# Moving a tile's down products between the gate and up projections, with the evictions and splits around them reordered

**Trace summary.** How to read it: one execution, slowest core, us unless ns; L and a number is a source line. 1 busy time by engine, 2 the same in 40 slices (tenths; PEclk the granted TensorE clock), 3 DMA queues, 4 the chain that set the end, 5 groups by cost and what they waited for, 6 DMA issues and landing times.

```text
span 1959.3 us, 22663 instructions
## 1 busy us (share of the span) xinstructions
PE 1737.0 (89%) x7616; PEld 1364.0 (70%) x7616; DVE 1225.0 (63%) x1916; ACT 668.7 (34%) x1195; POOL 756.2 (39%) x870
## 2 busy tenths in 40 slices
PE   6873989989898898989889798998989998989897
PEld 2332867767686776768777686776768777868686
DVE  4656574847648575674847657484765757575744
ACT  3442433242233423323242343324224333333332
POOL 2321344343344434334343344433434343334344
PEclk9996999989899998989989899998989999999999
DMA  7412210302121121211202121030212111111110
GB/s 218 138 65 76 76 54 33 113 28 81 49 91 60 38 96 34 86 54 54 98 22 92 38 103 54 33 118 22 89 41 75 54 60 54 54 54 54 55 43 22
DMA packets 78265, 131.32 MB, mean 67 GB/s; under 512 B 15667, under 2 KB 16190, under 8 KB 78150
## 3 DMA queue, kind: packets, MB, share of 16 engines
q1 hardware_dynamic: 78150, 129.88, 20.1%
HBM read 79.51 MB, written 50.34 MB: 66 GB/s over the span
## 4 chain that ended last, share of the span: by engine, by line
PE 56%; DVE 25%; issue 8%; ACT 6%; POOL 2%; SPq 1%; DMA 1%; DVEq 0%; POOLq 0%; ACTq 0%
PE gate_ps L1328 12%; PE up_ps L1328 11%; PE up_ps L1333 6%; PE gate_ps L1333 5%; PE y_ps L1350 5%; DVE y_acc L1035 5%; PE y_ps L1354 5%; DVE two L959 3%; PE bank L1266 3%; DVE ffn_x L1006 3%; DVE chan L933 3%; PE bank L1271 2%; DVE silu_up L1023 2%; PE bank L1296 1%; PE y_ps L1305 1%
## 5 line engine op out<-in xcount | busy, mean ns | idle before, releaser
L543 POOL TENSOR_TENSOR h<-silu_up,h 128x512 fp32r<-128x512 f32 x176 | 234.0, 1330 | 699.4 <-ACT h L710 699.4
L1328 PE MATMUL gate_ps<-ffn_x,gu_w 128*128 128x512 f32 x1408 | 380.1, 415 | 1.7 <-ACT ffn_x L696 1.7
L1035 DVE SCALAR_TENSOR_TENSOR y_acc<-y_ps,dn_scale,y_acc 128x512 f32<-128x512 f32 x480 | 328.8, 740 | 34.5 <-PE y_ps L1354 34.5
L1328 PE MATMUL up_ps<-ffn_x,gu_w 128*128 128x512 f32 x1408 | 347.9, 389 | 0.0
L1328 PEld LDWEIGHTS gate_ps<-ffn_x,gu_w 128*128 128x128 f32 x1408 | 281.8, 203 | 63.1 <-issue 2.1
L710 ACT ACTIVATE h<-silu_up 128x512 fp32r<-128x512 f32 x176 | 111.3, 632 | 561.8 <-DVE silu_up L1023 561.8
L1328 PEld LDWEIGHTS up_ps<-ffn_x,gu_w 128*128 128x128 f32 x1408 | 264.3, 188 | 55.2
L528 POOL TENSOR_TENSOR y_acc<-y_part,y_acc 128x512 f32<-128x512 f32 x160 | 211.1, 1319 | 236.4 <-ACT y_part L726 236.4
L1350 PE MATMUL y_ps<-h,dn_w 128*128 128x512 f32 x704 | 226.8, 437 | 82.9 <-DVE y_acc L1035 80.2
L1014 DVE SCALAR_TENSOR_TENSOR silu_up<-gate_ps,silu_up 128x512 f32<-128x512 f32 x176 | 120.9, 687 | 225.6 <-ACT silu_up L703 225.3
L1350 PEld LDWEIGHTS y_ps<-h,dn_w 128*128 128x128 f32 x704 | 130.8, 198 | 133.1 <-issue 88.9
(11 more groups left out here) (123 smaller groups left out, 2073.7 us busy)
## 6 DMA issues: line engine op xcount, KB each, us to landing
rows<-in_L_attn_u_dram SPq DMA_DIRECT2D x64, 256.0 KB, 5.8
ug_scratch<-ugo SPq DMA_DIRECT2D x64, 256.0 KB, 2.8
chan<-ug_scratch SPq DMA_DIRECT2D x64, 256.0 KB, 4.5
xb<-in_L_attn_u_dram SPq DMA_DIRECT2D x64, 256.0 KB, 3.7
xnew_scratch<-xb SPq DMA_DIRECT2D x64, 256.0 KB, 3.0
xb<-xnew_scratch SPq DMA_DIRECT2D x32, 256.0 KB, 2.6
two<-xnew_scratch SPq DMA_DIRECT2D x32, 256.0 KB, 3.3
out_dram<-xb SPq DMA_DIRECT2D x32, 256.0 KB, 2.0
```

The lines of the kernel that those rows point to most:

```text
L543: nc.gpsimd.tensor_tensor(H2[:, q % 2, :], S[:, q % 2, :], H1[:, q % 2, :].bitcast(F32), ALU.subtract).then_inc(S_["h2_ok"], 1)
L1035: nc.vector.scalar_tensor_tensor(out=acc[:, c_, :], in0=yps[c_][:, :], scalar=dscale[:, c_, i:i + 1], in1=acc[:, c_, :], op0=ALU.mult, op1 ...
L1328: nc.tensor.matmul(dst[:, :], w[:, k, col:col + P], X1[:, k, :], start=(k == 0 and w is W1), stop=False)
```

**Old kernel.**

| what | value |
|---|---|
| time, median of 3 | 1961.52 us (1961.17 to 1964.54) |
| profiled execution | 1961.03 us, span 1959.3 us |
| PE busy | 1737.0 us (89%) |
| DVE busy | 1225.0 us (63%) |
| POOL busy | 756.2 us (39%) |
| ACT busy | 668.7 us (34%) |
| mean granted TensorE clock | 0.940 |
| chain that ended last, by engine | PE 56%, DVE 25%, issue 8%, ACT 6% |

**Computes.**

```python
h = _layernorm(x) * (1 + ca) + sa
x = x + ga * attn(h)          # sigmoid gate, scan over the tokens, low-rank term from the mean
h = _layernorm(x) * (1 + cb) + sb
# ffn(h):
gate, up = split(h @ w_gu.T)             # w_gu: 2816 x 512, dequantised from 4 bits
y = (silu(gate) * up) @ w_down.T         # w_down: 512 x 1408
y = y / sqrt(mean(y * y) + 1e-6)
x = x + gb * y
```

**Modification.** On every engine the order of the work inside a tile changes; the arithmetic does not. On TensorE the down product of chunk i-1 goes from behind up i to between gate i and up i, for chunks 2 to 9; down 0 follows up 1, down 9 follows up 10, and down 10 goes behind gate 0 of the next tile. Two of the four hT2 transposes go ahead of up 9. VectorE and ScalarE share the eviction of down 0 (before, ScalarE's), and their evictions, the row normalisation, the X1 split and the evacuation of hT2 move to other places in their orders. GpSimd's additions and reciprocal roots follow.

```diff
--- before.py
+++ after.py
@@ -187,10 +187,10 @@
 
 
         def by_dve(n, i, c):
-            return 3 * (NCH - 1) * n + 3 * (i - 1) + c + 1
+            return (3 * NCH - 1) * n + (c + 1 if i == 0 else 3 * i + c)
 
         def by_act(n, i, c):
-            return (NCH + 3) * n + (c + 1 if i == 0 else 4 + i)
+            return (NCH + 1) * n + (c - 1 if i == 0 else 2 + i)
 
         def by_pool(n, i):
             return (NCH - 1) * n + i
@@ -569,28 +569,26 @@
             def step(n, with_a, with_p, with_next):
                 for i in range(NCH):
                     if i == 0 and n:
-                        add_part(n - 1, NCH - 2)
                         add_part(n - 1, NCH - 1)
-                    if i >= 3:
-                        add_part(n, i - 2)
-                    if with_next and i == 9:
-                        rstd_a(n + TPB + 1, 0)
-                        rstd_a(n + TPB + 1, 1)
                     if i == 1 and n:
                         for s in range(NSUB):
                             final(n - 1, s)
                         for s in range(NSUB):
                             add_out(n - 1, s)
-                    chunk_h2(n, i)
-                    if with_next and i == 9:
-                        rstd_a(n + TPB + 1, 2)
-                        rstd_a(n + TPB + 1, 3)
                     if with_a and i in (2, 3):
                         for e in (2 * i - 4, 2 * i - 3):
                             h_sum(n + TPB, e)
+                    if 2 <= i < NCH - 1:
+                        add_part(n, i - 1)
+                    chunk_h2(n, i)
+                    if i == NCH - 1:
+                        add_part(n, NCH - 2)
                     if with_p:
                         for s in {6: (0, 1), 7: (2,), 8: (3,)}.get(i, ()):
                             rstd_p(n + 1, s)
+                    if with_next and i in (7, 9):
+                        rstd_a(n + TPB + 1, i - 7)
+                        rstd_a(n + TPB + 1, i - 6)
 
             def h_sum(m, e):
 
@@ -612,7 +610,6 @@
             last = NB * TPB - 1
             for n in range(NB * TPB):
                 step(n, n + TPB <= last, n + 1 <= last, n + TPB + 1 <= last)
-            add_part(last, NCH - 2)
             add_part(last, NCH - 1)
             for s in range(NSUB):
                 final(last, s)
@@ -714,7 +711,7 @@
                 q = NCH * n + i
                 if i == 0:
                     act.wait_ge(S_["y_mm"], START + 4 * n)
-                    for c_ in range(DC):
+                    for c_ in (2, 3):
                         act.wait_ge(S_["d_mm"], 4 * q + c_ + 1)
                         nc.scalar.activation(acc[:, c_, :], yps[c_][:, :], ACT.Copy,
                                              scale=dscale[:, c_, 0:1]).then_inc(S_["acc_a"], 1)
@@ -822,24 +819,31 @@
             def step(n, j, with_a, with_p):
                 m, r = n + TPB, n + 1
                 for i in range(NCH):
+                    if i == 2:
+                        evict(n, 0)
+                        if with_a:
+                            split_h(m)
+                    chunk_sig(n, i)
                     if i == 0 and n:
-                        evict(n - 1, NCH - 2)
                         evict(n - 1, NCH - 1)
-                    if i >= 2:
-                        evict(n, i - 2)
-                    chunk_sig(n, i)
-                    if with_a and i == 1:
-                        x_block(m, 0, j, n)
-                        x_block(m, 1, j, n)
+                    if 2 <= i < NCH - 1:
+                        evict(n, i - 1)
                     if with_p and i == 5:
                         scan_mul(r, 2)
+                    if with_p and i == 9:
+                        h_evac(r, 0, (j + 1) % TPB)
+                        h_evac(r, 1, (j + 1) % TPB)
+                    if with_p and i == NCH - 1:
+                        for c_ in range(DC):
+                            split_x(r, c_, True)
                     chunk_h1(n, i)
+                    if i == NCH - 1:
+                        evict(n, NCH - 2)
                     if i == 0 and n:
                         final(n - 1)
-                    if with_a and i == 1:
-                        x_block(m, 2, j, n)
-                        x_block(m, 3, j, n)
-                        split_h(m)
+                    if with_a and i in (0, 1):
+                        x_block(m, 2 * i, j, n)
+                        x_block(m, 2 * i + 1, j, n)
                     if with_a and i in (2, 3):
                         for e in (2 * i - 4, 2 * i - 3):
                             gate_sig(m, e)
@@ -847,16 +851,12 @@
                         for e in {4: (0, 1), 5: (3,)}.get(i, ()):
                             scan_mul(r, e)
                         if i == 9:
-                            for c_ in range(DC):
-                                h_evac(r, c_, (j + 1) % TPB)
-                if with_p:
-                    for c_ in range(DC):
-                        split_x(r, c_, True)
+                            h_evac(r, 2, (j + 1) % TPB)
+                            h_evac(r, 3, (j + 1) % TPB)
 
             last = NB * TPB - 1
             for n in range(NB * TPB):
                 step(n, n % TPB, n + TPB <= last, n + 1 <= last)
-            evict(last, NCH - 2)
             evict(last, NCH - 1)
             final(last)
 
@@ -1026,10 +1026,17 @@
             def evict(n, i):
 
                 q = NCH * n + i
+                if i == 0:
+                    dve.wait_ge(S_["y_mm"], START + 4 * n)
+                    for c_ in (0, 1):
+                        dve.wait_ge(S_["d_mm"], 4 * q + c_ + 1)
+                        nc.vector.tensor_scalar(acc[:, c_, :], yps[c_][:, :], dscale[:, c_, 0:1], None,
+                                                ALU.mult).then_inc(S_["acc_v"], 1)
+                    return
                 for c_ in range(3):
                     dve.wait_ge(S_["d_mm"], 4 * q + c_ + 1)
-                    if i == 1:
-                        dve.wait_ge(S_["acc_a"], by_act(n, 0, c_))
+                    if i == 1 and c_ == 2:
+                        dve.wait_ge(S_["acc_a"], by_act(n, 0, 2))
                     else:
                         dve.wait_ge(S_["acc_v"], by_dve(n, i - 1, c_))
                     nc.vector.scalar_tensor_tensor(out=acc[:, c_, :], in0=yps[c_][:, :], scalar=dscale[:, c_, i:i + 1],
@@ -1167,26 +1174,21 @@
             def step(n, j, bt, with_a, with_p, with_next):
                 m, r = n + TPB, n + 1
                 for i in range(NCH):
+                    if i == 1 and n:
+                        for s in range(NSUB):
+                            final(n - 1, s)
+                    chunk_gs(n, i)
                     if i == 0 and n:
-                        evict(n - 1, NCH - 2)
                         evict(n - 1, NCH - 1)
-                    if i >= 3:
-                        evict(n, i - 2)
-                    if i == 1 and n:
-                        final(n - 1, 0)
-                        final(n - 1, 1)
-                    chunk_gs(n, i)
-                    if i == 1 and n:
-                        final(n - 1, 2)
-                        final(n - 1, 3)
                     if with_a and i == 2:
                         split_h(m)
+                    if 2 <= i < NCH - 1:
+                        evict(n, i - 1)
                     if with_p and i == 5:
                         scan(r, 2, (j + 1) % TPB)
-                        scan_tail(r, 1)
-                    if with_next and i == 9:
-                        norm_rows(m + 1, 0)
                     chunk_h(n, i)
+                    if i == 1:
+                        evict(n, 0)
                     if with_a and i in (2, 3):
                         for e in (2 * i - 4, 2 * i - 3):
                             gated(m, e, j)
@@ -1200,6 +1202,7 @@
                             scan(r, 1, (j + 1) % TPB)
                             scan_tail(r, 0)
                         if i == 5:
+                            scan_tail(r, 1)
                             scan(r, 3, (j + 1) % TPB)
                             scan_tail(r, 2)
                             scan_tail(r, 3)
@@ -1214,16 +1217,16 @@
                             add_x(r, 3)
                             norm_p(r, 2, after=3)
                             norm_p(r, 3)
-                    if with_next and i == 9:
-                        norm_rows(m + 1, 1)
+                    if with_next and i in (7, 9):
+                        norm_rows(m + 1, (i - 7) // 2)
                 if with_p:
                     for c_ in range(DC):
                         split_x(r, c_)
+                evict(n, NCH - 2)
 
             last = NB * TPB - 1
             for n in range(NB * TPB):
                 step(n, n % TPB, n // TPB, n + TPB <= last, n + 1 <= last, n + TPB + 1 <= last)
-            evict(last, NCH - 2)
             evict(last, NCH - 1)
             for s in range(NSUB):
```

(35 more changed lines are left out.)

**Predicted.** TensorE was taken to bound the main loop, losing time in a tile's last chunks. From 1961.5 us, 183 removed and 38 given back made 1817; about 1 us x 15 more at the next gate made 1802, range 1765 to 1850.

**Outcome.** The edit saved 8.4% of the run time.

| what | before | after |
|---|---|---|
| time, median | 1962.51 us (1961.17 to 1964.54, 4 runs) | 1798.45 us (1797.23 to 1800.85, 4 runs) |
| ratio | | 0.9165 (95% interval 0.9149 to 0.9181) |
| span of the profiled execution | 1959.3 us | 1795.4 us |
| TensorE busy | 1737.0 us | 1667.7 us |
| TensorE idle (span less busy) | 222.3 us | 127.7 us |

A forecast was written before the change was run, and what follows sets the result against it.

The forecast's parts named there:

- the two gaps at a tile's end: Before the transposes into the FFN input (4.53 us) and the last down product (5.15 us): about 13 us lost per full tile.
- The main cause: At a tile's end, down 9 and the next gate 0 cover the input split and VectorE's eviction, against the 5.15 us gap.
- The gap ahead of the hT2 transposes: Late in a tile: moving row normalisation behind its chunk's up eviction and two transposes ahead of up removes the 4.53 us stall.
- its rival: Chunks 7 to 9: normalised rows come too late, a gap over 10 us in each of 15 tiles, 1970 us; slower 0.04.
- The price at the boundary: After up 10: VectorE's work of about 7 us against 5 covered, a wait of 2 us x 15 = 30 us.
- The price elsewhere: Elsewhere in each tile: about 0.5 us given back, 8 us in the sum.
- 13 and 9 removed: At tile ends: 13 us at each of 12 full boundaries (156), about 9 at three without the attention part (27).
- the next gate's start: Behind the boundary, outside the stage counted: the next gate's slow start gives a further gain of about 1 us x 15.
- The slow four: Matmuls behind the gaps at a tile's end run slow, 2.45 us for four.

**Why the prediction was right.**

The forecast was 1802 us, and 1798.45 was measured. The direction, the main mechanism and the size held. That the number came within 4 us is in part luck: the sum drew the whole gain from the two gaps at a tile's end, about 160 us, but with the moves that close those gaps, and without the rest, the kernel gained 135.5 us. Some 28 us came with the rest, chiefly the placement between gate and up and the small moves around it, for which the sum has no term.

**The main cause: the last down product of a tile behind the next tile's gate.** Right. Before, TensorE waited 5.15 us in every tile for VectorE, which split the next input ahead of the eviction that freed the PSUM bank. With this part alone (down product 10 behind gate 0, and the X1 split and the evictions reordered for it) the kernel took 1849.44 us against 1962.06: 112.6 us, over two thirds of the gain, at 15 boundaries. TensorE's idle time fell by 78.2 us, 5.2 per boundary; its busy time fell by 38.4 us, mostly by the clock. The kernel before shows the price: behind each of the two long gaps of a full tile stands a stretch of matmuls at 0.50, the 1.2 GHz level (windows of TensorE: length, busy, clock, DMA share, GB/s):

```profile
860.88:867.70 6.82, 5.14 (x16) 0.50 0.01 2
877.94:884.76 6.82, 6.24 (x14) 0.50 0.00 0
```

Half of the 11.4 us of matmuls in them, 5.7 us, is an upper estimate of what the lower clock cost in a full tile; with the whole change TensorE is busy 5.3 us less there (100.12 against 105.37). The Trainium skill, on the page "TensorE: Matmul & The Clock Gate", section "HAM oscillation — how this bites in real kernels", tells of kernels in which recurring waits between bursts of matmuls send the clock back to its lower level each time. The traces agree for these two gaps, 4.53 and 5.15 us, though the waits here are for other engines and there for DMA.

**The gap ahead of the hT2 transposes: the mechanism was too simple.** The prediction let the 4.53 us gap go with the row normalisation and the two advanced transposes together, and took this gap for one in all 12 full tiles; it stands in 11. That VectorE, loaded in chunks 7 to 9, might open a new gap was only its rival, not a term of the sum. With the normalisation moved alone the kernel took 1933.31 us, 28.7 us gained, where the gap and the slow matmuls behind it were expected to give 66. The gap closed to 0.19 us, but the half of the normalisation that went to chunk 7 delayed VectorE's eviction there, and a new 1.73 us gap opened. In the changed kernel the normalisation could go back to chunk 9 without bringing the gap back: the rest of the change was enough for that, most likely the first two transposes and their evacuation, which no longer stand behind H1 of that chunk; no run moved these alone. The normalisation's new place still earned its keep, 36.8 us, but at the tile boundary, where a late VectorE makes gate 0 wait for the X2 splits (25.0 us in all).

**The placement between gate and up: not in the sum at all, a loss by itself, and part of the 28 us in company.** Alone on the old kernel it cost 40.3 us (2002.33 against 1962.06): with a down product right behind gate, whatever delays VectorE's product of the chunk before delays TensorE sooner. With the boundary and normalisation parts in place but without it, and without the smaller moves that come with it (a scan's tail behind the product of chunk 5, the two advanced transposes, VectorE taking half of the first eviction), the kernel took 1826.54 us; the full change took 1798.45. Putting only that scan tail back in front of the product cost 23.2 us. So placement and scan tail belong together. How the 28 us divide between the placement and the other small moves was not separated further, and no run shows that the placement gains anything by itself.

**What those 28 us are made of.** Without the placement TensorE idled 4.0 us less in the whole execution than with it (123.7 against 127.7 us), and yet was busy 30.1 us longer for the same 7616 matmuls. The granted clock is not the main reason. Without the placement, a gap of 1.70 us opens ahead of the down product in chunk 8 in eleven tiles; behind it the clock fell in seven of them and stayed at 1.00 in four, and the tiles take the same time either way. Windows of TensorE over four tiles without the placement, two of each kind, and then over one of the changed kernel (length, busy, clock, DMA share, GB/s):

```profile
617.42:723.10 105.68, 101.84 (x467) 1.00 0.21 73
723.10:828.72 105.62, 101.79 (x466) 1.00 0.21 70
1042.68:1148.35 105.67, 102.61 (x467) 0.98 0.21 73
1148.35:1254.08 105.73, 102.51 (x466) 0.98 0.21 70
```

```profile
717.13:820.61 103.48, 100.13 (x466) 1.00 0.21 72
```

At 1.00 in both, a full tile still takes 2.1 to 2.2 us longer without the placement, and TensorE is busy 1.7 us longer in it. Much of that lies in the down products. Their H1 halves, first without the placement and then with it (count, busy us, mean ns, idle time before them and what ended it):

```profile
L1344 PE MATMUL y_ps<-h,dn_w 128*128 128x512 f32 x704 | 224.9, 421 | 30.4 <-DVE y_acc L1032 26.0
```

```profile
L1351 PE MATMUL y_ps<-h,dn_w 128*128 128x512 f32 x704 | 199.9, 401 | 19.8 <-ACT h L707 17.0
```

Without the placement the down products wait 26.0 us for VectorE's evictions; with it they wait mainly for H1. VectorE frees one bank per eviction, 0.67 us apart, and a down product that catches up with it goes at that pace, with part of the wait counted as busy time. That this makes up the 28 us is read from the traces; no run changed it alone.

**The price at the boundary: mis-sized, 2 us forecast, 0.16 measured.** The forecast took 0.8 to 1.2 us for a split of X2, from two of them in 2.35 us. In the changed kernel each takes 0.683 to 0.693 us. VectorE's timeline of the kernel before, with the four splits, and then GpSimd's:

```profile
873.50 4.21 DVE L1006 TENSOR_TENSOR ffn_x<-chan,ffn_x 128x512 fp32r<-128x512 f32 x4 [1.22 <-ACT ffn_x L696]
```

```profile
873.03 1.27 POOL L543 TENSOR_TENSOR h<-silu_up,h 128x512 fp32r<-128x512 f32 x1 [5.70 <-ACT h L710]
875.68 1.49 POOL L528 TENSOR_TENSOR y_acc<-y_part,y_acc 128x512 f32<-128x512 f32 x1 [1.39 <-ACT y_part L726]
```

The same of the kernel after:

```profile
810.94 2.50 DVE L1006 TENSOR_TENSOR ffn_x<-chan,ffn_x 128x512 fp32r<-128x512 f32 x4
```

```profile
813.07 1.52 POOL L543 TENSOR_TENSOR h<-silu_up,h 128x512 fp32r<-128x512 f32 x1 [4.04 <-ACT h L707]
814.56 1.28 POOL L528 TENSOR_TENSOR y_acc<-y_part,y_acc 128x512 f32<-128x512 f32 x1
```

Before, two GpSimd operations fall into the splits, which take 4.21 us for four; after, ScalarE rounds X1 ahead of H1, so GpSimd has nothing to do until the fourth split, and they take 2.50 us. In the run with the normalisation back at chunk 9, GpSimd overlaps the splits again in the eleven tiles that have the normalisation, and there they take 4.65 us for four. The Trainium skill, on the page "SBUF — State Buffer", section "🔬 SBUF: two separate sides", says that a VectorE operation with two inputs in SBUF and a GpSimd operation that reads SBUF hold a shared pair of ports one after the other; the rows agree in direction, 4.21 and 4.65 us with overlap against 2.50 with next to none.

**The price elsewhere: mis-sized the other way.** The forecast gave half a microsecond per tile; a full tile now has gaps of 0.78, 1.28, 0.18, 0.17 and 0.62 us, 3.0 us in all. Together with the boundary's 0.16 that is 3.2 us per full tile, against 2.5 forecast: two errors that nearly cancelled. In sum the forecast gave a full tile 11.5 us less and a later one 7.5 (13 and 9 removed, 1 for the next gate's start, 2.5 given back); measured were 12.4 and 8.0.

**The slow four: in part misread.** The prediction took 2.45 us for four matmuls behind the gap as a sign of the clock. The four matmuls that follow in the timeline of the kernel before, and the windows of both, split it:

```profile
880.77 1.91 PE L1354 MATMUL y_ps<-h,dn_w 128*128 128x512 f32 x4
```

```profile
878.50:880.97 2.47, 2.45 (x5) 0.50 0.00 0
880.97:882.68 1.71, 1.71 (x6) 0.50 0.00 0
```

The clock is at 0.50, the 1.2 GHz level, in both stretches. Four matmuls that wait for nothing take 1.91 us there; the other 0.5 us of the 2.45 are the pace of VectorE's three evictions (0.67 us each), which free one bank at a time.

**What to carry to other kernels.**

Where one engine is the bound, look for the point at which it waits for a chain that starts with its own last result, and put an independent piece of its work there: the next tile's gate covered the split and the evictions, and that alone gave 112.6 of 164 us. Before placing a product closer to its producer, move side work (scan tails, normalisation) behind the producer's step: the same placement cost 40 us without those moves and was part of a gain with them. Count busy time of the bounding engine as well as its gaps: 69 of the 164 us were busy time, most of it the same matmuls at a higher clock. But look for the cause in the tiles before naming the clock: the 30 us of busy time that went with the placement and the small moves around it went mainly at a clock of 1.00.

**What the runs showed of the hardware that was not expected.**

- The length of a gap did not decide the clock. With both main parts and without the rest, gaps of 1.70 to 1.72 us were followed by a lower clock in seven tiles and by 1.00 in four. In the changed kernel gaps of 1.75 to 1.80 us in three tiles left it at 1.00. With the normalisation back at chunk 9, two gaps of 1.08 to 1.12 and 1.17 to 1.18 us, half a microsecond of matmuls between them, were followed by a lower clock in all eleven tiles.
- What a lower clock cost depended on the tile. With both main parts and without the rest, the full tiles above took 105.67 and 105.73 us with it and 105.62 and 105.68 without. With only the scan tail put back, a tile in which it fell behind a gap of 1.44 us took 105.97 us against 104.31 in one in which it did not:

```profile
622.70:727.01 104.31, 100.01 (x466) 1.00 0.23 74
727.01:832.98 105.97, 101.68 (x466) 0.98 0.21 70
```

- A 128x512 subtraction on VectorE with both inputs in SBUF took 0.683 to 0.693 us in all 64 cases of the changed kernel, where a GpSimd operation at most begins beside the fourth of a tile (and then took 1.52 us, where 1.27 is its time in the kernel before), and up to 1.745 us in the kernel before, where GpSimd ran beside the first and the fourth.
